# Indices spread by TensorE into PSUM, eight tables looked up on chip, features stored by fours

### What does this kernel compute?

```python
e = jnp.stack([tbl_0[ids[:, 0]], ..., tbl_25[ids[:, 25]]], axis=1)
combined = jnp.concatenate([dense[:, None, :], e], axis=1)          # 2048 x 27 x 128
interactions = jnp.einsum('bnd,bmd->bnm', combined, combined)
z = jnp.concatenate([dense, interactions[:, _TRIU_I, _TRIU_J]], axis=1)
h = jnp.concatenate([z, dense], axis=1)
h = jnp.maximum(h @ W_top1 + b_top1, 0.0)                            # 607 -> 512
h = jnp.maximum(h @ W_top2 + b_top2, 0.0)                            # 512 -> 256
y = h @ W_top3                                                       # 256 -> 1
```

### What was edited?

Seven things differ.

- `make_wide`: a matmul of a repeated identity column with all the batches' indices (fp16) writes a unit's indices to 125 partitions of a PSUM bank, and VectorE compares from there. The copy of the indices in HBM, its loads and the `wide` buffers go.
- Eight tables are looked up in place of seven: the fourth unit has two tables, and 18 are gathered, 36 a batch.
- `x_t` holds four samples of a feature side by side, where one sample's features lay side by side. Products are copied out with four groups side by side, and the DMAs that turn them read every fourth partition.
- The marks live in a ring of twelve, where there were two whole units; a lookup takes its tables in turn for each mark.
- The layers use the banks of the products, and the banks that they had hold the spread indices.
- The first batch has its own order of lookups, marks, table splits and dense features; the tables are loaded in one go, and ScalarE waits for the weights after that batch.
- The raw indices and the weights' raw copies share a store, so the weights are loaded once the indices are worked out.

```diff
-    SPLIT_ORDER = [0, 3, 1, 2]
...
+    RING = 12
+    PER_BATCH = sum(UC)
...
-    INDICES_AFTER = [[[], [2], [3], [], [0]],
-                     [[], [1], [], [], []]]
...
-    MARKS_AFTER = [[[(1, 4, 8)], [], [], [(2, 0, 8)], [(3, 0, 10)]],
-                   [[], [(0, 0, 4)], [(0, 4, 8)], [], [(1, 0, 4)]]]
-    BUFFERS = 2
...
+    MARKS_AFTER = [[[(1, 4, 8)], [], [(2, 0, 4)], [(2, 4, 8)], [(3, 0, 4)]],
+                   [[(3, 4, 10)], [(0, 0, 4)], [(0, 4, 8)], [(1, 0, 4)], []]]
+
+    FIRST_LOOKUPS_AFTER = [[[], [0], [1], [], []],
+                           [[2], [3], [], [], []]]
+    FIRST_MARKS_AFTER = [[[], [(1, 4, 8)], [(2, 0, 4)], [(2, 4, 8)], [(3, 0, 4)]],
+                         [[(3, 4, 10)], [], [], [], []]]
+    FIRST_SPLIT_AFTER = [[[0], [], [1], [2], [3]], [[], [], [], [], []]]
+    FIRST_DENSE_AFTER = 4
+    WIDE_BANKS = 2
...
+    def before_in_ring(at):
+
+        return (0, at - RING) if at >= RING else (1, at + (PER_BATCH - 1 - at) // RING * RING)
...
-        early = x_t[1][:, :].bitcast(i32)
...
-        wide = [sb(f"wide{b}", [HR, THIRDS, max(THIRD) + 2], fp16) for b in range(BUFFERS)]
-        marks_store = [sb(f"marks{b}", [HR, UC[b] * max(PADDED)], fp32r) for b in range(BUFFERS)]
...
+        ident_half = sb("ident_half", [BATCHES * HOT, BATCHES * HOT], fp16)
+        marks = sb("marks", [HR, RING, HP * BATCH], fp32r)
...
+        early = mlp_store[:, :].bitcast(i32)
...
-        ps_h = [ps(f"ps_h{b}", [P, 512]) for b in range(MLP_BANKS)]
-        ps_y = ps_h[0]
...
+        ps_w = [ps(f"ps_w{b}", [P, 512]) for b in range(WIDE_BANKS)]
+
+        hidden_banks = [bank[:, 0:BATCH] for bank in ps_g]
+        y_bank = ps_g[Y_BANK][0:1, 0:BATCH]
+        tail_banks, tail_y_bank = [bank[:, 0:BATCH] for bank in ps_w], ps_w[0][0:1, 0:BATCH]
...
-                    own = prod[s * N:(s + 1) * N, s * N + 1:(s + 1) * N, :, :].rearrange("n m t g -> n m (t g)")
+                    own = prod[s:GC:LANES, LANES + s:GC:LANES, :, :].rearrange("n m t g -> n m (t g)")
...
-            for u in SPLIT_ORDER:
-                for h in UNITS[u]:
-                    sp.dma_start(hot_raw[h], hot_tables[h].rearrange("(p c) d -> p (c d)", c=HC[h])
-                                 ).then_inc(hot_in[h], 16)
-                if u == SPLIT_ORDER[0]:
-
-                    sp.wait_ge(hot_index_ready, 1)
-                    sp.dma_start(hot_scratch[:, 0:BATCHES * HOT * BATCH].rearrange("o (r b) -> (o r) b", b=BATCH),
-                                 hot_index[:, :]).then_inc(hot_index_out, 16)
...
-                    for b in range(BUFFERS):
-                        sp.wait_ge(wide_in[b], 16)
+            for h in range(HOT):
+                sp.dma_start(hot_raw[h], hot_tables[h].rearrange("(p c) d -> p (c d)", c=HC[h])
+                             ).then_inc(hot_in[h], 16)
+            sp.wait_ge(index_step, 6)
+            sp.wait_ge(hot_step, 3)
             sp.dma_start(w_dense2, w_dense.rearrange("(a p) h -> p a h", a=2)).then_inc(weights_in, 16)
...
-                    nc.vector.tensor_scalar(marks[u][:, c, :], wide[u % BUFFERS][:, :, 0:THIRD[u]],
+                    back, of = before_in_ring(at)
+                    if not (first and back):
+                        dve.wait_ge(marks_read, marked(i - back, 0) + of + 1)
+                    nc.vector.tensor_scalar(marks[:, at % RING, :], ps_w[u % WIDE_BANKS][0:HR, :],
                                             row_number[:, at:at + 1], None, ALU.is_equal).then_inc(marks_ready, 1)
...
-                        x_t[t][:, :].rearrange("p (g s n) -> p s g n", s=LANES, n=N)[:, :, :, 0],
+                        x_t[t][:, :].rearrange("p (g n s) -> p s g n", s=LANES, n=N)[:, :, :, 0],
...
-                    x_t[t][:, :].rearrange("p (b n) -> p n b", n=N)[:, 1 + fs.start:1 + fs.stop, :],
-                    bank[:, 0:len(fs), :]).then_inc(x_t_ready, 1)
+                    x_t[t][:, :].rearrange("p (g n s) -> p n g s", n=N, s=LANES)[:, 1 + fs.start:1 + fs.stop, :, :],
+                    bank[:, 0:len(fs), :].rearrange("p j (g s) -> p j g s", s=LANES)).then_inc(x_t_ready, 1)
...
-            make_marks(0, 0, 0, UC[0], free=False)
-            split_tables(0)
+            make_marks(0, 0, 0, 8, first=True)
+            make_marks(0, 1, 0, 4, first=True)
             take_batch(0, first=True)
...
+                if t == 1 and r == Y_BANK and not first and not mlp_in_tail:
+                    pe.wait_ge(y_ready, i)
...
-                for k, h in enumerate(UNITS[u]):
-                    for c in range(UC[u]):
+                for c in range(UC[u]):
+                    pe.wait_ge(marks_ready, marked(i, u) + c + 1)
+                    for k, h in enumerate(UNITS[u]):
...
+            def make_wide(i, u):
+                for k, h in enumerate(UNITS[u]):
+                    row = ident_half[:, bass.ds(i * HOT + h, 1)].broadcast_to([BATCHES * HOT, HR])
+                    last = nc.tensor.matmul(ps_w[u % WIDE_BANKS][0:HR, k * BATCH:(k + 1) * BATCH], row,
+                                            hot_index[:, :], start=True, stop=True)
+                last.then_inc(wide_ready, 1)
...
+                elif not tail:
+
+                    pe.wait_ge(prod_ready, tiles(i + 1, 0) * ROUNDS + ROUNDS - len(banks) + k + 1)
...
+                        for u in (FIRST_LOOKUPS_AFTER if first else LOOKUPS_AFTER)[t][q]:
                             lookup(i, u, first)
+                            if u + WIDE_BANKS < LOOKUPS:
+                                make_wide(i, u + WIDE_BANKS)
+                            elif not last:
+                                make_wide(i + 1, u + WIDE_BANKS - LOOKUPS)
...
-                nc.scalar.copy(prod[:, :, t, r * RG:(r + 1) * RG].rearrange("p c k -> p k c"),
-                               ps_g[r % ROUND_BANKS][0:GC, 0:RG * GC].rearrange("p (k c) -> p k c", k=RG)
+                nc.scalar.copy(prod[:, :, t, r * RG:(r + 1) * RG],
+                               ps_g[r % ROUND_BANKS][0:GC, 0:RG * GC].rearrange("p (k c) -> p c k", k=RG)
...
-            def load_indices(i, u):
...
-                        x_t[t][:, :].rearrange("p (b n) -> p n b", n=N)[:, n:n + size, :],
-                        ps_g[u][:, 0:size * BATCH].rearrange("p (k t b) -> p t k b", k=size, t=SLOTS)[:, t, :, :])
+                        x_t[t][:, :].rearrange("p (g n s) -> p n g s", n=N, s=LANES)[:, n:n + size, :, :],
+                        ps_g[u][:, 0:size * BATCH].rearrange("p (k t g s) -> p t k g s", k=size, t=SLOTS,
+                                                             s=LANES)[:, t, :, :, :])
...
-            act.wait_ge(hot_index_out, 32)
-            load_indices(0, 0)
-            load_indices(0, 1)
...
+            slot(0, 0, products=False, mlp=False)
+            slot(0, 1, mlp=False)
             act.wait_ge(weights_in, 64)
-            slot(0, 0, products=False, mlp=False)
-            act.wait_ge(hot_lo_ready, HOT)
-            slot(0, 1, mlp=False)
...
-    hot = sorted(range(TABLES), key=lambda f: sizes[f])[:7]
+    hot = sorted(range(TABLES), key=lambda f: sizes[f])[:8]
```

More of the change, by code:

```diff
@@ L40, in dlrm_tower @@
     OUTS = C1 + C2
-    MLP_BANKS = 2
     ROUND_BANKS = 4
+    Y_BANK = 2
     HP = 2
@@ L49, in dlrm_tower @@
     UC = [HC[unit[0]] for unit in UNITS]
-    SPLIT_ORDER = [0, 3, 1, 2]
-    SPLIT_BY = [sum(len(UNITS[v]) for v in SPLIT_ORDER[:SPLIT_ORDER.index(u) + 1]) for u in range(LOOKUPS)]
+    RING = 12
+    PER_BATCH = sum(UC)
     ROUNDS_AFTER = [[[0, 1, 2, 3], [4, 5, 6, 7], [], [], []],
@@ L66, in dlrm_tower @@
     TAKE_DENSE_AFTER, SPLIT_DENSE_AFTER = 2, 4
-    MARKS_AFTER = [[[(1, 4, 8)], [], [], [(2, 0, 8)], [(3, 0, 10)]],
-                   [[], [(0, 0, 4)], [(0, 4, 8)], [], [(1, 0, 4)]]]
-    BUFFERS = 2
[L71 to L75, removed]
+    MARKS_AFTER = [[[(1, 4, 8)], [], [(2, 0, 4)], [(2, 4, 8)], [(3, 0, 4)]],
[7 more added lines that the diff above has]
+    WIDE_BANKS = 2
+    assert PAIR_N <= HALF and CHUNKS == 5 and LOOKUPS == 4 and UC == [8, 8, 8, 10] and HOT == 8
+    assert max(table.shape[0] for table in hot_tables) <= 2048 and LOOKUPS % WIDE_BANKS == 0
     assert all(HC[h] == UC[u] and HC[h] * HR == hot_tables[h].shape[0]
@@ L91, in marked, with made_wide @@
     def marked(i, u):
-        return i * sum(UC) + sum(UC[:u])
+        return i * PER_BATCH + sum(UC[:u])
+    def before_in_ring(at):
+        return (0, at - RING) if at >= RING else (1, at + (PER_BATCH - 1 - at) // RING * RING)
+    def made_wide(i, u):
+        return i * LOOKUPS + u + 1
     out_v = out.rearrange("b o -> o b")
@@ L117, in dlrm_tower @@
         IDS = SLOTS * BATCHES * GATHERED
-        early = x_t[1][:, :].bitcast(i32)
[L119 to L122, removed]
         LATE = UNITS[-1][0]
         hot_raw = [prod_store[0:HR, COLS[h]:COLS[h + 1]] for h in range(LATE)]
-        behind = 2 * (IDS + GATHERED + BATCH) + 2 - COLS[LATE]
-        hot_raw += [x_t[1][0:HR, behind + COLS[h]:behind + COLS[h + 1]] for h in range(LATE, HOT)]
```

(158 more changed lines are left out.)

19 lines of the change are left out of this document (9 added, 10 removed).

### What does the profiler show before the change?

How to read it: one execution, slowest core, us unless ns; L and a number is a source line. 1 busy time by engine, 2 the same in 40 slices (tenths; PEclk the granted TensorE clock), 3 DMA queues, 4 the chain that set the end, 5 groups by cost and what they waited for, 6 DMA issues and landing times.

```text
span 438.0 us, 7961 instructions
## 1 busy us (share of the span) xinstructions
PE 353.8 (81%) x2800; PEld 331.2 (76%) x2800; DVE 272.7 (62%) x446; ACT 179.3 (41%) x280; POOL 295.0 (67%) x314
## 2 busy tenths in 40 slices
PE   0234549977799699996999789979899799978997
PEld 0134539967799699896889679979889688978976
DVE  3179259989836874858645983688385774594110
ACT  0211114821546227541736154623654173615833
POOL 5787713777777777777777777777777777777000
PEclk9998858998999889998999999999999899989999
DMA  3448422264313742255224632374226531462040
GB/s 121 106 142 229 166 44 42 67 147 100 66 50 76 151 97 59 66 130 120 62 54 98 151 73 54 69 160 93 55 60 139 112 65 50 105 148 55 7 112 5
DMA packets 56559, 40.58 MB, mean 93 GB/s; under 512 B 46222, under 2 KB 50302, under 8 KB 56542
## 3 DMA queue, kind: packets, MB, share of 16 engines
q0 software_dynamic: 9728, 19.94, 20.7%
q1 hardware_dynamic: 34654, 16.82, 14.2%
q10 hardware_dynamic: 12160, 3.59, 3.9%
HBM read 33.16 MB, written 7.17 MB: 92 GB/s over the span
## 4 chain that ended last, share of the span: by engine, by line
POOL 32%; PE 22%; DMA 16%; issue 15%; DVE 7%; SPq 4%; ACT 2%; POOLq 1%; DVEq 0%; ACTq 0%
POOL x L305 32%; DVE marks L371 6%; DMA x<-tbl,index_now 6%; PE ps_g L490 6%; DMA small_sb<-small 4%; PE ps_h L542 4%; PE ps_g L508 4%; PE ps_t L477 3%; DMA wide<-hot_scratch 2%; PE ps_h L577 2%; DMA hot_scratch<-hot_index 2%; SPq L253 1%; ACT prod_store L638 1%; PE ps_h L585 1%; DMA scratch<-prod_store 1%
## 5 line engine op out<-in xcount | busy, mean ns | idle before, releaser
L305 POOL DMA_INDIRECT x<-tbl,index_now x304 | 294.0, 967 | 109.7 <-issue 103.4
L371 DVE TENSOR_SCALAR marks<-wide,row_number 125x513 fp32r<-125x513 f16 (+1 forms) x272 | 159.2, 655 | 20.6 <-DMA wide<-hot_scratch 20.6
L414 DVE COPY x_t<-ps_t 128x512 f32<-128x512 f32 (+1 forms) x80 | 90.1, 1131 | 98.0 <-PE ps_t L477 97.9
L508 PE MATMUL ps_g<-marks,hot_hi 125*128 125x256 f32 x464 | 130.0, 314 | 17.4 <-DVE marks L371 11.4
L508 PE MATMUL ps_g<-marks,hot_lo 125*128 125x256 f32 x464 | 124.9, 303 | 0.0
L508 PEld LDWEIGHTS ps_g<-marks,hot_hi 125*128 125x128 f32 x464 | 99.3, 214 | 18.9 <-issue 17.9
L638 ACT COPY prod_store<-ps_g 108x432 f32<-108x432 f32 x128 | 102.6, 930 | 21.7 <-PE ps_g L490 21.5
L490 PE MATMUL ps_g<-x_t 128*108 128x108 f32 x1024 | 103.1, 259 | 2.2 <-ACT x_t L684 1.3
L490 PEld LDWEIGHTS ps_g<-x_t 128*108 128x108 f32 x1024 | 99.9, 175 | 4.0 <-ACT x_t L684 2.2
L477 PE MATMUL ps_t<-ident,x 128*128 128x128 f32 x304 | 51.7, 295 | 61.3 <-DMA x<-tbl,index_now 49.3
L508 PEld LDWEIGHTS ps_g<-marks,hot_lo 125*128 125x128 f32 x464 | 99.0, 213 | 0.0
(11 more groups left out here) (67 smaller groups left out, 149.5 us busy)
## 6 DMA issues: line engine op xcount, KB each, us to landing
scratch<-prod_store SPq DMA_DIRECT2D x32, 175.5 KB
x<-tbl,index_now POOLq DMA_INDIRECT x304, 2.6
wide<-hot_scratch ACTq DMA_DIRECT2D x24, 125.2 KB
prod_store<-tbl SPq DMA_DIRECT2D x6, 500.0 KB
mlp_store<-scratch SPq DMA_DIRECT2D x24, 117.0 KB
scratch<-prod_store SPq DMA_DIRECT2D x32, 42.2 KB
dense_new<-dense SPq DMA_DIRECT2D x8, 128.0 KB
mlp_store<-w_pair SPq DMA_DIRECT2D x1, 702.0 KB
```

Of the source, the lines that this page charges most:

```text
L305: pool.indirect_dma_start(out=x[t][:, n, :], out_offset=None, in_=tables[n], in_offset=bass.IndirectOffsetOnAxis(ap=index_now[t][:, n:n + ...
L371: nc.vector.tensor_scalar(marks[u][:, c, :], wide[u % BUFFERS][:, :, 0:THIRD[u]], row_number[:, at:at + 1], None, ALU.is_equal).then_inc(m ...
L414: nc.vector.tensor_copy(x_t[t][:, :].rearrange("p (b n) -> p n b", n=N)[:, 1 + fs.start:1 + fs.stop, :], bank[:, 0:len(fs), :]).then_inc(x ...
L508: last = nc.tensor.matmul(bank[:, k * BATCH:(k + 1) * BATCH], part[:, at:at + D], marks[u][:, c, k * BATCH:(k + 1) * BATCH], start=(c == 0 ...
```

### How long did it take before?

| | before |
|---|---|
| median of three runs | 439.02 us (437.99 to 439.32) |
| profiled execution, its own time / its span | 439.84 us / 438.0 us |
| TensorE matmuls, busy in the span | 353.8 us (81%) |
| GpSimd | 295.0 us (67%) |
| VectorE | 272.7 us (62%) |
| ScalarE | 179.3 us (41%) |
| mean granted clock of TensorE | 0.949 |
| chain that ended last, by engine | POOL 32%, PE 22%, DMA 16%, issue 15%, DVE 7%, the rest 8% |

### Faster or slower?

The kernel now needs 7.1% less time.

The kernel takes 408.06 us (median of four runs, 406.15 to 408.78) against 439.17 us in the same runs: a ratio of 0.9292, with a 95% interval of 0.9273 to 0.9311. The time lies in the forecast range, 2 us from the forecast; the way there differs in several steps.

What follows compares the result with a forecast made beforehand. GpSimd's gathers and TensorE were taken to share the limit, with TensorE just above after the change. The sum 53 + 7 x 46.3 + 31.5 = 409 us of span gave about 410 us as timed, range 396 to 426.

Steps and rivals of the forecast that it cites:

- The start: Start of the kernel: the second batch's gathers begin near 53 us instead of 71.42 us, with 3 us of slack.
- The steady part: Seven batches: 46.3 us each on TensorE, just above GpSimd's 45.2 us; about 1.4 us gained a batch, 10 us altogether.
- the sum of busy time: TensorE in each batch: 43.0 us busy plus 28 matmuls at 0.118 us, 3.3 us, gives 46.3 us.
- The copies: VectorE: copies into x_t fall from 1,186 to some 700 ns; marks read from PSUM stay near 731 ns.
- the forecast's slow outcome: VectorE: if reading PSUM slows copies, about 52 us a batch, ending near 463 us; chance of slower 0.05.
- The tail: Behind the seven batches: 32.5 us stays, less 1 us for faster copies, so 31.5 us.

### Why the total was right and several of its steps were not

**The main cause of the gain.** GpSimd's gathers run end to end, and the change leaves it 16 fewer of them and a shorter pause: the last gather begins at 371.8 us where it began at 404.5 us. Sixteen gathers at 1.25 us are 20.0 us; the pause ahead of the second batch falls from 14.4 to 2.9 us, which is 11.5 us; the part behind the last gather grows by 1.6 us. That makes 29.9 us of the 31.1 us by which the span fell; the rest are small pauses. With seven tables looked up instead of eight and all else of the change kept, the kernel took 425.7 us, so the eighth table is worth 17.6 us; that is less than 20.0 us because the gathers then pause less (one begins each 1.27 us, against 1.28 us). Shares that come from taking out one part do not add up: without the eighth table the whole rest of the change, at 425.7 us, is only 3.0 us below the old kernel with only the hand-over of the next batch's indices moved forward (428.7 us; see the start, below).

**What the gain needs.** Fewer gathers help only if TensorE and VectorE keep up. With `x_t` alone put back into the old layout the kernel took 419.6 us: a batch of TensorE then takes 46.9 us, longer than 36 gathers at 1.256 = 45.2 us, and the end is set by TensorE's backlog, not by GpSimd. With the product copies alone put back it took 407.8 us, the same as the changed kernel. In the changed kernel TensorE is close behind GpSimd: on the chain that ended last TensorE has 34% and GpSimd 28%, where it was 22% and 32%.

**The start: right size, wrong cause.** The prediction put the second batch's gathers at 53 us; they begin at 54.52 us, from 71.42 us. But it said that lookups, tables, weights and the indices' round trip held TensorE and with it the buffers. That step failed: the weights and the indices were late, but they held another path. TensorE had emptied the first tile's buffers by 49.6 us, and the gathers were held by VectorE's hand-over of the next indices (69.95 us), which stood behind marks whose own indices were late, because ScalarE, which loads them, waited for the weights until 56.42 us. Moving that hand-over, with one chunk's copy, ahead of those marks in the old kernel let the second batch follow the first without a pause, at 58.51 us, and brought the time to 428.7 us, a ratio of 0.9758 (0.9733 to 0.9784).

**The steady part: the wrong engine and too small a gain.** The prediction added 28 matmuls at 0.118 us to TensorE's 43.0 busy us, made 46.3 us the batch, just above GpSimd, and so a gain of 10 us in seven. From the second batch's first gather to the last of all it was 333.1 us and is 317.3 us: 15.8 us gained, and a seventh of the 317.3 us is 45.3 us, near the 36 x 1.256 = 45.2 us of GpSimd's gathers. The failed step is the sum of busy time. It left out the two transposes a batch that go with the two gathers, and it took busy time for work. From 110 to 360 us the changed kernel's TensorE shows 247.6 busy us for 2,080 matmuls, 0.119 us each; with `x_t` put back it shows 246.3 us for 2,013, 0.122 us each, at the same granted clock of 1.00. So busy time is no fixed price for a matmul, even at one clock; that it takes in waiting is the likely reading, which no run shows by itself. And an engine that looks full is not yet at its limit: with 64 more matmuls the kernel took 409.3 us, 1.2 us more, where the sum would add 8 x 0.118 us a batch, 6.6 us in seven. The Trainium skill, "Perfetto Trace Analysis", section "Identifying the Most-Contended Engine", calls matmul busy time a poor measure of how near TensorE is to its limit, and points to the share of peak arithmetic done and the weight loads' busy share. This case agrees with the first part: 49.1 and 49.96 of 50 us busy went with times only 1.2 us apart.

**The copies: right speed, wrong worth.** Some 700 ns was forecast for the copies into `x_t`, and 686 ns was measured, so scattered writes had made them slow, not the reading of PSUM; the forecast's slow outcome, 463 us with PSUM as the cause, fell with that. Marks read from PSUM take 745 ns. But the sum gave faster copies 1 us, in the tail, and nothing in the batches, since VectorE had idle time. The layout of `x_t` is worth 11.5 us in the changed kernel. On the chain VectorE's copies, its marks and TensorE's lookups form a ring in which each waits for the other, and ScalarE's copies into `x_t` stand on it once a batch; how the 11.5 us divide between the two engines' copies is not shown, as both were put back together. Idle time on VectorE was no proof that its instructions were off the path.

**The tail.** Forecast at 31.5 us by a count of batches; by the same count it is 406.9 - 54.52 - 7 x 45.3 = 35.3 us. The faster product copies did not shorten it: on the chain TensorE's last 64 product matmuls (6.09 us) now stand where ScalarE's last eight copies (6.27 us) stood. These misses, 1.5 us late at the start, some 7 us too slow in the batches and 4 us too short in the tail, nearly cancel, so that the total fits better than its parts is luck.

Not settled: what each of the other parts (the indices spread by TensorE, the shared banks, the first batch's order) is worth by itself; none was taken out alone. Nor is it shown which of them brought the hand-over forward in the changed kernel.

### What carries over to other kernels?

Ask of a pause what instruction releases it and what stands ahead of that one on its engine: here a copy of 0.17 us behind late marks made a pause of 14 us, and moving it ahead of them gave 11 us. Do not add matmul time to TensorE's busy time and call the sum a limit while the engine still waits for data; issue its added work twice and see. An engine with a third of its time idle can still slow the kernel if it stands in a ring with the busiest one, so make its slowest instructions shorter, or longer, and measure, before calling them free.

### What did the runs show of the hardware?

- VectorE's copies from PSUM into `x_t` cost 2.13 ns an element where each element lands 27 words from the last ((1,186 - 913) / 128), and 1.04 ns where four lie side by side ((686 - 421) / 256, the 256-element form taking 421 ns). The Trainium skill, "Vector Engine (DVE) Microarchitecture Reference", section "5.2 Measured stream behaviour on trn2", has full rate from aligned runs of two adjacent words on, and 2.5 ns for a destination stepped by 24 words an element. The trace agrees on the first, with runs of four, and shows 2.13 ns for a step of 27.
- ScalarE gains likewise with the new layouts: 128 x 256 elements into `x_t` fell from 716 to 378 ns, and product copies from 930 to 518 ns, although those now read PSUM in steps of 108 words.
